# An attention block in fp32 on one core: when weights and x are loaded, when y is freed, and the order of evictions

## What was changed

SyncE gives up the place of weights and x behind the save of the squares: in each step it now waits until the score tiles of unit n+2 are done, issues what is due of x (all four chunks, in step 1) and of the weights, and then waits for the squares and saves them. Weights of head 3 are loaded in step 2 where it was step 1. In step 4 TensorE projects both halves of the last values together, chunk of y by chunk (`last_values`), and counts each of the first three chunks that it has finished with; ScalarE begins `y_hi` of a chunk on that count. VectorE makes all four transposes of a step ahead of the evictions in steps 1 to 6, where the two took turns. ScalarE evicts the second projection of a step ahead of the third pair of `turned`, where it came between the third and the fourth. At the start, y of the first batch comes ahead of the split of the second head's weights.

```diff
--- before.py
+++ after.py
@@ -200,6 +200,8 @@
         dve_turn = sem("dve_turn")
         pool_turn = sem("pool_turn")
         act_turn = sem("act_turn")
+        y_used = sem("y_used")
+        sp_turn = sem("sp_turn")
 
         staged = [blocks[:, :, :, :].rearrange("p g c n -> p (g c n)")[:, 0:PIECE],
                   blocks[:, :, :, :].rearrange("p g c n -> p (g c n)")[:, PIECE:2 * PIECE],
@@ -297,29 +299,25 @@
 
             sp.wait_ge(blocks_ready, TILES)
             save_blocks(0)
-            for n in (1, 2):
-                sp.wait_ge(blocks_ready, TILES * (n + 1))
-                save_blocks(n)
-            sp.wait_ge(w_saved, 4 * DMA_DONE)
-            sp.wait_ge(w_loaded[0], DMA_DONE)
-            sp.wait_ge(w_loaded[1], DMA_DONE)
-
             def load_weights(h, free_at):
                 sp.wait_ge(ring_ready, free_at)
                 sp.dma_start(w_now[:, h % 2, :, :].rearrange("p a n -> p (a n)").bitcast(F32),
                              w_split[h % HEADS].rearrange("p a n -> p (a n)").bitcast(F32)
                              ).then_inc(w_loaded[h % 2], DMA_DONE)
 
+            sp.wait_ge(w_saved, 4 * DMA_DONE)
+            sp.wait_ge(w_loaded[0], DMA_DONE)
+            sp.wait_ge(w_loaded[1], DMA_DONE)
+            load_weights(2, FIRST.count(("q", 0, 1)))
+            for n in (1, 2):
+                sp.wait_ge(blocks_ready, TILES * (n + 1))
+                save_blocks(n)
+
             def batch(b, last):
                 place = batch_place(b, last)
 
                 def load_x(c):
                     sp.dma_start(x_in[:, c, :], x[b + 1, c * P:(c + 1) * P, :]).then_inc(x_loaded[c], DMA_DONE)
-
-                if not last:
-                    sp.wait_ge(y_ready, CC * (b + 1))
-                    load_x(0)
-                    load_x(1)
 
                 def store(m, half):
                     sp.wait_ge(rows_ready, 2 * CC * b + CC * half + m + 1)
@@ -336,25 +334,29 @@
                             store(m, 0)
                         for m in range(CC):
                             load_rows(m, 0)
+
                     if n + AHEAD < UNITS or not last:
-                        sp.wait_ge(blocks_ready, TILES * UNITS * b + TILES * (n + AHEAD + 1))
-                        save_blocks(n + AHEAD)
+                        sp.wait_ge(scores_ready, TILES * UNITS * b + TILES * (n + AHEAD + 1))
+                        sp.sem_inc(sp_turn, 1)
                     if n == 1 and not last:
-                        load_x(2)
-                        load_x(3)
-                    if n == 1:
+                        sp.wait_ge(y_ready, CC * (b + 1))
+                        for c in range(CC):
+                            load_x(c)
+                    if n == 2:
                         load_weights(3, place.count(("vt", 1, 1)))
                     if n in (3, 5) and not last:
                         load_weights((n + 5) // 2, place.count(("vt", (n + 1) // 2, 1)))
                     if n == 7 and not last:
                         load_weights(2, place.count(("vt", NEXT, 1)))
+                    if n + AHEAD < UNITS or not last:
+                        sp.wait_ge(blocks_ready, TILES * UNITS * b + TILES * (n + AHEAD + 1))
+                        save_blocks(n + AHEAD)
                 for m in range(CC):
                     store(m, 1)
                 if not last:
                     for m in range(CC):
                         load_rows(m, 1)
 
-            load_weights(2, START_N)
             with sp.Fori(0, BATCHES - 1) as b:
                 batch(b, False)
             batch(BATCHES - 1, True)
@@ -497,10 +499,9 @@
                 act.activation(in_query_order(o_hi, n), in_block_order(attended[:, :]), ACT.Copy).then_inc(o_hi_ready, 1)
 
             weights(0)
-            weights(1)
             for c in range(CC):
                 y_part(0, c)
-            for i in range(2, HEADS + 1):
+            for i in range(1, HEADS + 1):
                 weights(i)
             act.wait_ge(q_bias_scaled, 1)
             for result in (("k", 0, 0), ("k", 0, 1), ("q", 0, 0)):
@@ -549,17 +550,21 @@
                         high_part(b, s, 1)
                     if split:
                         high(place, split.pop(0))
-                    if attends:
-                        high_part(b, s, 2)
                     if split:
                         high(place, split.pop(0))
                     if attends:
+                        high_part(b, s, 2)
                         high_part(b, s, 3)
                     for result in split:
                         high(place, result)
                     if s == 4 and not last:
-                        act.wait_ge(ring_ready, place.count(("vt", 3, 1)))
                         for c in range(CC):
+                            if c < CC - 1:
+                                act.wait_ge(y_used, (CC - 1) * b + c + 1)
+                                act.sem_inc(act_turn, 1)
+                            else:
+                                act.wait_ge(ring_ready, place.count(("vt", 3, 1)))
+                                act.sem_inc(act_turn, 1)
                             y_part(b + 1, c)
 
             with act.Fori(0, BATCHES - 1) as b:
@@ -663,9 +668,9 @@
             whole_mean(0, FIRST)
             whole_variance(0, FIRST)
             weights(0)
-            weights(1)
             for c in range(CC):
                 y_part(0, c)
+            weights(1)
             weights(2)
             for result in (("k", 0, 0), ("k", 0, 1), ("q", 0, 0)):
                 finish(FIRST, result)
@@ -741,7 +746,7 @@
                     for t in range(TILES):
                         if scored:
                             turn(ahead, t)
-                        if t < TILES - 1 and results:
+                        if t < TILES - 1 and s >= UNITS - 1 and results:
                             finish_next()
                     while results:
                         finish_next()
@@ -876,6 +881,18 @@
                         pe.wait_ge(attended_free, UNITS * b + UNITS + h)
                     run(place, result)
 
+                def last_values():
+
+                    both = ("vt", 3, 0), ("vt", 3, 1)
+                    pe.wait_ge(ring_free, place.count(both[1]) - RING)
+                    for c in range(CC):
+                        for result in both:
+                            done = project_y(psum_of(place, result), 3, V, result[2], PASSES * c, PASSES * (c + 1))
+                            if c == CC - 1:
+                                done.then_inc(ring_ready, 1)
+                        if c < CC - 1:
+                            done.then_inc(y_used, 1)
+
                 def attend_pairs(n, i):
                     if i == 0:
                         pe.wait_ge(attended_free, UNITS * b + n + 1)
@@ -905,8 +922,12 @@
                     if s + AHEAD < UNITS or not last:
                         scores(UNITS * b + s + AHEAD, 2)
                         scores(UNITS * b + s + AHEAD, 3)
-                    for result in results:
-                        fill(result)
+                    if s == 4 and not last:
+                        fill(results.pop(0))
+                        last_values()
+                    else:
+                        for result in results:
+                            fill(result)
                     if s < UNITS:
                         attend_pairs(s, 0)
                         if s + AHEAD + 1 < UNITS or not last:
```

## The program it belongs to

```python
def attention_block(x, gn_weight, gn_bias, qkv_w, qkv_b, out_w, out_b):   # x: 16 x 512 x 32 x 32
    mean = jnp.mean(x, axis=(1, 2, 3), keepdims=True)
    var = jnp.var(x, axis=(1, 2, 3), keepdims=True)
    y = (x - mean) / jnp.sqrt(var + 1e-5)
    y = y * gn_weight[None, :, None, None] + gn_bias[None, :, None, None]
    y = y.reshape(b, c, s).transpose(0, 2, 1)
    q, k, v = jnp.split(y @ qkv_w.T + qkv_b, 3, axis=-1)
    q, k, v = (heads(q), heads(k), heads(v))
    attn = softmax(jnp.einsum('bhqd,bhkd->bhqk', q, k) / jnp.sqrt(128.0))
    o = jnp.einsum('bhqk,bhkd->bhqd', attn, v).transpose(0, 2, 1, 3).reshape(b, s, c)
    o = o @ out_w.T + out_b
    return x + o.transpose(0, 2, 1).reshape(b, c, h, w)
```

## Baseline

| what | before |
|---|---|
| median of three runs | 3172.87 us |
| the profiled execution's own time | 3158.57 us |
| its span | 3156.8 us |
| TensorE busy | 2947.6 us (93%) |
| VectorE busy | 2015.6 us (64%) |
| GpSimd busy | 1902.5 us (60%) |
| ScalarE busy | 1472.3 us (47%) |
| DMA, mean of the span | 237 GB/s |
| TensorE waiting for `turned` of GpSimd, whole span | 84.9 us in 72 waits |
| TensorE waiting for `probs` of ScalarE, whole span | 72.5 us in 20 waits |
| median landing of a half of `turned` (1 MB) | 10.2 us |
| median landing of a head's weights (1.5 MB) | 13.2 us |

### Its profile

One profiled execution on the slowest core, in us unless ns is written; L12 is line 12 of the kernel. 1 busy time (PEld: TensorE's weight loads), 2 busy tenths in 40 slices (PEclk: granted clock), 3 DMA queues, 4 the chain that ended last, 5 costly groups with the idle time before them and its releaser, 6 DMA issues.

```text
span 3156.8 us, 40264 instructions
## 1 busy us (share of the span) xinstructions
PE 2947.6 (93%) x12864; PEld 2388.4 (76%) x12864; DVE 2015.6 (64%) x2581; ACT 1472.3 (47%) x2126; POOL 1902.5 (60%) x1130
## 2 busy tenths in 40 slices
PE   5899899898999999999999999989989999998996
PEld 4678787787877878878777777878778787787875
DVE  6575766657666575766657667576665756666562
ACT  4354544535445454544535445444454544535352
POOL 4565656656666475665657557565665756646564
PEclk9899999999999999999999999999999999999998
DMA  6768767677777767868677686776777778686765
GB/s 235 236 208 247 254 216 257 224 233 256 227 259 228 247 217 246 282 194 276 210 235 269 214 281 212 244 256 224 248 238 238 235 237 268 208 278 204 240 227 171
DMA packets 265782, 747.99 MB, mean 237 GB/s; under 512 B 18720, under 2 KB 18720, under 8 KB 257312
## 3 DMA queue, kind: packets, MB, share of 16 engines
q1 hardware_dynamic: 130320, 477.16, 48.2%
q10 hardware_dynamic: 135312, 268.46, 24.9%
HBM read 437.27 MB, written 308.28 MB: 236 GB/s over the span
## 4 chain that ended last, share of the span: by engine, by line
PE 54%; DMA 23%; issue 8%; DVE 6%; POOL 5%; ACT 2%; SPq 1%; ACTq 1%; DVEq 0%; POOLq 0%
PE ring L770 27%; DMA turned<-squares_dram 20%; PE attended L770 13%; PE bank L770 13%; POOL turned L397 4%; DVE y_lo L607 2%; DVE neg_max L612 1%; DMA squares_dram<-blocks 1%; DVE blocks L620 1%; ACT turned_hi L482 1%; DMA out_dram<-rows 1%; DVE bn L579 1%; POOL probs L391 1%; SPq L293 1%; ACT y_hi L461 1%
## 5 line engine op out<-in xcount | busy, mean ns | idle before, releaser
L397 POOL TENSOR_TENSOR turned<-turned,turned_hi 128x1024 fp32r<-128x1024 f32 x512 | 1229.8, 2431 | 107.7 <-ACT turned_hi L482 106.8
L391 POOL TENSOR_SCALAR probs<-probs,row_scale 128x1024 f32<-128x1024 f32 x512 | 576.6, 1128 | 1101.0 <-DVE row_scale L616 1100.5
L476 ACT ACTIVATE probs<-bank,neg_max 128x1024 f32<-128x1024 f32 x512 | 572.3, 1118 | 1081.5 <-DVE neg_max L612 1053.4
L770 PE MATMUL ring<-y_hi,w_now 128*128 128x512 f32 x3072 | 974.7, 392 | 19.3 <-DVE y_lo L607 9.1
L612 DVE TENSOR_REDUCE neg_max<-bank 128x1 f32<-128x1024 f32 x512 | 609.8, 1216 | 202.5 <-PE bank L770 191.7
L770 PEld LDWEIGHTS ring<-y_hi,w_now 128*128 128x128 f32 x3072 | 580.4, 189 | 146.0 <-issue 14.8
L482 ACT ACTIVATE turned_hi<-turned 128x1024 fp32r<-128x1024 f32 x512 | 519.7, 1052 | 360.3 <-DMA turned<-squares_dram 360.2
L620 DVE STREAM_TRANSPOSE blocks<-probs 128x1024 f32<-128x1024 f32 x512 | 632.2, 1236 | 77.7 <-DMA squares_dram<-blocks 65.1
L770 PE MATMUL ring<-y_lo,w_now 128*128 128x512 f32 x1536 | 600.2, 391 | 0.0
L770 PE MATMUL bank<-k_hi,q_hi 128*128 128x512 f32 x1024 | 422.8, 413 | 85.4 <-ACT probs L476 72.5
L770 PE MATMUL attended<-turned_hi,v_hi 128*128 128x512 f32 x1024 | 414.4, 405 | 85.4 <-POOL turned L397 84.9
(11 more groups left out here) (57 smaller groups left out, 2602.7 us busy)
## 6 DMA issues: line engine op xcount, KB each, us to landing
squares_dram<-blocks SPq DMA_DIRECT2D x512, 512.0 KB, 8.1
turned<-squares_dram ACTq DMA_DIRECT2D x256, 1024.0 KB, 10.2
w_now<-w_split_dram SPq DMA_DIRECT2D x62, 1536.0 KB, 13.2
x_in<-x_dram SPq DMA_DIRECT2D x64, 512.0 KB, 8.0
rows<-x_dram SPq DMA_DIRECT2D x128, 256.0 KB, 5.6
out_dram<-rows SPq DMA_DIRECT2D x128, 256.0 KB, 8.9
w_split_dram<-w_now SPq DMA_DIRECT2D x2, 1536.0 KB, 8.9
blocks<-w_qkv_dram SPq DMA_DIRECT2D x2, 768.0 KB, 8.2
```

The lines of the kernel that those rows point to most:

```text
L391: pool.tensor_scalar(probs[:, t, :], probs[:, t, :], row_scale[:, t:t + 1], 1.0, ALU.mult, ALU.mult).then_inc(probs_ready, 1)
L397: pool.tensor_tensor(turned[:, :, pair, :], turned[:, :, pair, :].bitcast(F32), turned_hi[:, :, pair, :].bitcast(F32), ALU.subtract).then_ ...
L476: act.activation(probs[:, t, :], scores_of(t), ACT.Exp, bias=neg_max[:, t:t + 1], accum_out=row_sum[:, t:t + 1]).then_inc(exp_ready, 1)
L770: done = nc.tensor.matmul(psum, left, right, start=(m == 0), stop=(m == final))
```

## A guess before measuring

TensorE was taken to bound the kernel almost everywhere, busy 183.64 of 191.41 us in one batch. The terms, 15 x (3.55 + 1.39 - 1.3) = 55 us gained, gave 3118 us, between 3058 and 3190; faster 0.70, same 0.09, slower 0.21.

## Timing with the edit

New time over old: 0.971, so faster.

The changed kernel takes 3082.46 us (median of three runs, 3076.42 to 3082.64) where the kernel before takes 3172.87: 0.971 of it (95% interval 0.9692 to 0.9728), 90 us less.

What follows compares the result with a forecast made beforehand.

Steps and rivals of the forecast that it cites:

- the end of step 4 was the place of the loss: There, where VectorE makes the next batch's y, lie 6.18 of TensorE's 7.77 idle us in one batch.
- 3.55 us of waiting for the save of the squares: End of step 4: VectorE's transposes waited this long for the save of the step before; all of it was to go.
- ScalarE's late y_hi: End of step 4: ScalarE came late to y_hi, having waited 4.59 us for the second half of turned.
- half of the slow matmuls behind the gap, 1.39 us: The 12 matmuls after step 4's gap take 5.49 us against 2.72 elsewhere; half of the excess was to go.
- loads in mid-step cost 1.3 us a batch: Cost taken for q_lo behind all four transposes, and weights and x meeting turned's second half in five other steps.
- The danger named as the way to a slower end: Loads delay turned's second half 1 us in each of five steps: 22 us lost, 3195 us; slower had 0.21.
- The sum of the loop: Over 15 batches, 15 x (3.55 + 1.39 - 1.3) = 55 us gained.
- freeing y by chunks adds little: Little by itself: y_hi stood behind the landing, and GpSimd normalises chunks 2 and 3 late; no size given.
- the 8.95 us a batch: Most that can be had at the end of step 4, idle time plus slow matmuls: 134 us over 15 batches.

Runs made afterwards that it cites:

- the timeline with the loads alone: The kernel before with only SyncE's part of the change, at the start and in the loop: 3252.5 us, ratio 1.0265.

## Looking back

### Why the prediction was right in direction and range, and which steps of it failed

The forecast was 3118 us, between 3058 and 3190, for a measured 3082.46 us: a gain of 55 us was expected and 90 us came. The main cause of the gain is that TensorE's idle time at the end of step 4 was shortened from 6.73 to 4.11 us a batch, because VectorE begins the four y_lo 4.45 us earlier there, while the rest of the batch did not get longer for it (2.54 to 2.01 us of idle time); TensorE's busy time fell by 1.00 us a batch besides. A second, smaller cause is the start, 10.3 us, of which 6.7 came with SyncE's part of the change alone.

VectorE comes to y_lo when two things are done: its own transposes and evictions, and y_hi, which ScalarE begins behind its share of the second half of `turned`. Before, both were late. Of the 4.45 us, 2.75 are its wait for y_hi, which is gone because the second half of `turned` lands 7.1 us earlier; 1.12 are the earlier beginning of its transposes, of which 1.05 were the wait for the save; the rest is that transposes and evictions in blocks take less than in turns. Putting back either the loads or VectorE's order loses a part of it (us behind the transposes of v in step 4, mean of 15 batches):

| kernel | second half of `turned` lands | y_hi begins | transposes end | y_lo begins | y_lo ends |
|---|---|---|---|---|---|
| before | 14.74 | 16.67 | 15.10 | 17.85 | 25.20 |
| with the change | 7.63 | 11.05 | 11.53 | 13.40 | 21.79 |
| with the loads alone put back | 11.86 | 13.80 | 11.54 | 14.96 | 25.60 |
| with VectorE's order alone put back | 9.84 | 11.96 | 14.98 | 14.97 | 24.34 |

The whole gain takes three parts together: weights and x in mid-step, all transposes ahead of the evictions on VectorE, and the second projection ahead of the third pair on ScalarE. With the loads put back alone the kernel took 3142.39 us, with VectorE's order put back 3177.79, with ScalarE's 3118.99.

Point by point:

- **That the end of step 4 was the place of the loss: right.** The 4.20 us a batch for which TensorE waited for an exponential are gone; its wait for GpSimd's `low_part` at that place rose from 2.6 to 4.1 us.
- **That VectorE would be freed of 3.55 us of waiting for the save of the squares: it went, but the term was wrong in size.** The step that failed is to take one batch for all: 3.55 us was the longest of these waits at the end of step 4, and the mean of 15 batches was 1.05. Of the two reasons given for its going, loads out of the way and squares ready earlier, each is enough at this place: with VectorE's new order and the loads put back the wait is gone, and with the new loads and VectorE's old order 0.08 us are left. In the other steps the loads were not the reason: over the whole span the transposes waited 59.8 us for saves with VectorE's old order and the loads in mid-step, 65.1 before.
- **That ScalarE's late y_hi, behind the second half of `turned`, had a part in it: right, but the sum gave it no term.** It was the larger part, 2.75 us a batch of VectorE's waiting, and 0 in the batch that was read. In the 24 us behind the variance ScalarE waited 5.56 us a batch for landings before and not at all after; with only the weight load near the end of step 4 put back it waited 2.57 us, and y_hi began at 13.87 us instead of 11.05. So the loads did stand in the way here, of this landing and, less, of the save.
- **That half of the slow matmuls behind the gap, 1.39 us, would come back: wrong.** The 24 matmuls around the gap went from 8.31 to 8.02 us, 0.29 less: the scores got quicker and the values slower, and the granted clock still stands at its lower level for 5.4 us a batch (6.1 before). The rest of the 1.00 us of busy time lies elsewhere in the batch; what made it is open.
- **That loads in mid-step cost 1.3 us a batch against the second half of `turned`: wrong as a price of the loads.** With SyncE's part only in the kernel before, the period rose from 192.61 to 200.18 us and the time to 3252.5 us. The danger named as the way to a slower end, that the loads put that landing back in the other steps, was real and larger than priced, because each engine takes its work in order: the late landing holds ScalarE, ScalarE's k_hi and q_hi hold VectorE, and transposes and TensorE's free banks stand behind that. VectorE waited 218.5 us for k_hi there, 104.3 before and 29.1 with the change:

```profile
DVE k_lo L637 <- ACT k_hi L469: 104.3, 86, 8.3
...
DVE k_lo L638 <- ACT k_hi L470: 218.5, 81, 7.7
...
DVE k_lo L642 <- ACT k_hi L471: 29.1, 18, 2.9
```

- **The sum of the loop came close, in part by luck:** the wait for the save, half of the slow matmuls and the price of the loads made 3.55 + 1.39 - 1.3 = 3.64 us a batch, and 4.15 were measured. By what TensorE did, the 4.15 are 4.20 of the wait for the exponential and 1.00 of busy time, less 1.05 by which its other idle time grew (5.07 to 6.12). The wait for the save was a third of its term, the wait for y_hi that made up for it had none, the slow matmuls stayed, and the price was held near 1.3 by the two new orders. Most of the difference between 55 and 90 us lies outside the terms: the start was left out (10.3 us), and the profiled execution of before was 14 us quicker than its median.
- **That freeing y by chunks adds little: right.** Put back alone, the ratio is 0.9711 against 0.971: y_lo begins at the same time, 13.40 us behind the transposes of v, since VectorE's own evictions come before it.
- **Why not all of the 8.95 us a batch was had** that the idle time and the slow matmuls there were reckoned at: where TensorE waited for an exponential behind VectorE's y_lo, it now waits for GpSimd's `low_part` (3.27 and 1.52 us in one batch), which stands behind the two normalisations of x and runs beside y_lo. No kernel was run that moves these apart, so what the remaining 4.11 us would give is open.

Not settled: VectorE's order and ScalarE's were each put back, but neither was run alone in the kernel before. Together, without the new loads in the loop, they left the loop nearly as it was: 24 us were won in all, 10 of them at the start, and the idle time by the profile was 0.64 us a batch less at the end of step 4 and 1.51 us more elsewhere.

### What to carry to other kernels

Where a transfer is moved into a stretch with another transfer, ask which engine waits for that one, and what stands behind the wait in that engine's program, and then behind that on the next engine: here the move of the loads cost 84 us with the old orders, its gain at the start included, and was worth 68 us in the loop with the new ones. Work that does not need the landing goes ahead of the wait for it; only then move the load. And a part of a change that costs time when it stands alone can carry a gain beside others, so put parts back one at a time as well as trying them alone.

### What the hardware showed beside this

VectorE and GpSimd slow each other where y_lo runs beside GpSimd's elementwise work. In the changed kernel one normalisation takes 1.20 us and the next, beside y_lo, 3.21; a `low_part` takes 2.42 us beside a transpose and evictions, and two take 6.60 where y_lo runs beside the most of them; a y_lo takes up to 3.14 us where the shortest takes 1.28. Over the whole run the median of a single y_lo went from 1282 to 1996 ns by the change, as its place moved to where GpSimd is busy: the four took 8.39 us in the mean batch where they had taken 7.35, so of the 4.45 us by which VectorE came to them earlier (17.85 to 13.40 us behind the transposes of v) 3.41 were left at their end.

The Trainium skill, in "SBUF — State Buffer", section "SBUF: two separate sides", says that a VectorE operation with two inputs in SBUF and a GpSimd operation that reads SBUF share one pair of ports as an exclusive lock held for the whole instruction. This trace agrees so far as y_lo has two such inputs and the long times are those of instructions of the two engines that overlap in it; which of them held the other, it does not show.

On the landings: a half of `turned` and the weights go by two queues, and the timeline with the loads alone shows ScalarE waiting 6.36 us for a half, until 1056.12 us, with weights issued at 1044.59 us; over the batches that wait of step 7 rose from 1.79 to 6.66 us. The Trainium skill, in "DMA: Bandwidth & Descriptors", section "Queues, rings and completion order", says that each DMA engine goes round between the queues for which it has work. The later landing agrees with that; no run here shows the order within a DMA engine.
